# A perceiver layer on one core: second-block logits read from PSUM, constant matmuls before the first keys, another order of tokens and tail keys

**Profiler page.** One profiled execution on the slowest core, in us unless ns is written; L12 is line 12 of the kernel. 1 busy time (PEld: TensorE's weight loads), 2 busy tenths in 40 slices (PEclk: granted clock), 3 DMA queues, 4 the chain that ended last, 5 costly groups with the idle time before them and its releaser, 6 DMA issues.

```text
span 797.8 us, 15899 instructions
## 1 busy us (share of the span) xinstructions
PE 752.7 (94%) x5873; PEld 593.3 (74%) x5873; DVE 501.7 (63%) x921; ACT 329.0 (41%) x642; POOL 356.7 (45%) x445
## 2 busy tenths in 40 slices
PE   6989999999999999999999999899897779999997
PEld 5768888888888888888888888646653347887885
DVE  5823574565566466456457556748599986657564
ACT  5424434334235244244343323402454465545452
POOL 3824674664665656557457455400699200000000
PEclk9989999999999999999999999999999999999999
DMA  8321212012021111201201131200020013444442
GB/s 322 127 105 62 79 58 87 30 57 85 30 84 58 52 63 56 85 30 56 85 30 56 33 150 44 93 1 1 1 81 1 1 48 106 152 141 136 154 127 113
DMA packets 18099, 61.40 MB, mean 77 GB/s; under 512 B 2192, under 2 KB 4880, under 8 KB 15120
## 3 DMA queue, kind: packets, MB, share of 16 engines
q1 hardware_dynamic: 18064, 60.90, 22.3%
HBM read 58.80 MB, written 2.10 MB: 76 GB/s over the span
## 4 chain that ended last, share of the span: by engine, by line
PE 83%; DVE 11%; ACT 2%; issue 2%; DMA 1%; DVEq 0%; SPq 0%; ACTq 0%
PE bank L484 69%; PE bank L696 3%; PE bank L523 3%; PE bank L540 2%; DVE Pn L1161 1%; DVE p L1344 1%; PE bank L531 1%; DVE hqsq L1308 1%; DVE dq L1306 1%; DVE xres L1091 1%; DVE s L1342 1%; DVE m L1335 1%; DMA ctxs<-in_ctx 1%; DVE lg L1332 1%; DVE r L1072 1%
## 5 line engine op out<-in xcount | busy, mean ns | idle before, releaser
L484 PE MATMUL bank<-ctxT,wkT 128*128 128x512 f32 x768 | 187.9, 394 | 8.0 <-DVE ctxT L1115 7.6
L484 PE MATMUL bank<-wvT,ctxT 128*128 128x512 f32 x768 | 189.5, 396 | 0.0
L484 PEld LDWEIGHTS bank<-ctxT,wkT 128*128 128x128 f32 x768 | 141.1, 189 | 35.9 <-issue 8.3
L484 PEld LDWEIGHTS bank<-wvT,ctxT 128*128 128x128 f32 x768 | 140.8, 188 | 27.6
L393 POOL TENSOR_TENSOR ctxT<-ctxs,ctxT 128x2048 fp32r<-128x2048 f32 x15 | 69.0, 4603 | 98.2 <-ACT ctxT L858 98.2
L484 PE MATMUL bank<-xn3T,wT 128*128 128x512 f32 x384 | 93.8, 397 | 3.2 <-issue 3.2
L854 ACT COPY V<-bank 128x512 f32<-128x512 f32 x64 | 37.6, 587 | 134.2 <-PE bank L484 133.9
L1178 DVE COPY PT<-bank 128x512 f32<-128x512 f32 x64 | 43.8, 687 | 77.3 <-PE bank L523 77.3
L484 PEld LDWEIGHTS bank<-xn3T,wT 128*128 128x128 f32 x384 | 73.0, 191 | 20.4 <-issue 4.0
L917 ACT ACTIVATE Pn<-Pn,nmax 128x257 f32<-128x257 f32 x128 | 63.7, 499 | 51.5 <-DVE nmax L1166 51.5
L1161 DVE TENSOR_TENSOR Pn<-bank,biasmask 128x257 f32<-128x257 f32 x128 | 49.7, 420 | 53.0 <-PE bank L484 53.0
(11 more groups left out here) (152 smaller groups left out, 1015.9 us busy)
## 6 DMA issues: line engine op xcount, KB each, us to landing
ctxs<-in_ctx SPq DMA_DIRECT2D x15, 1024.0 KB, 4.8
w_int<-in_ffn_w SPq DMA_DIRECT2D x24, 512.0 KB, 3.6
w_scan<-in_ffn_w SPq DMA_DIRECT2D x16, 576.0 KB, 3.7
w_int<-in_ffn_w SPq DMA_DIRECT2D x24, 256.0 KB, 2.6
xres<-in_x_bt SPq DMA_DIRECT2D x2, 1024.0 KB, 11.0
xres<-in_x_tb SPq DMA_DIRECT2D x1, 2048.0 KB, 7.7
out<-xres SPq DMA_DIRECT2D x4, 512.0 KB, 3.1
masku<-in_mask SPq DMA_DIRECT2D x16, 64.2 KB, 4.3
```

Source lines behind the costliest of these rows:

```text
L484: ins = pe.matmul(dst, lhs(a), rhs(b), start=first and n == 0, stop=last and n == len(passes) - 1)
```

**Timings so far.**

| what | before |
|---|---|
| median of 3 runs | 799.33 us (798.84 to 800.98) |
| the profiled execution's own time | 799.51 us |
| span of its trace | 797.8 us |
| PE (TensorE) busy | 752.7 us, 94% |
| DVE (VectorE) busy | 501.7 us, 63% |
| POOL (GpSimd) busy | 356.7 us, 45% |
| ACT (ScalarE) busy | 329.0 us, 41% |
| POOL copies `qbd<-qT`, 32x128, L404 | mean 305 ns |
| chain that ended last | PE 83%, DVE 11%, ACT 2%, issue 2%, DMA 1% |

**Computes.**

```python
x = x + xattn(layernorm(x), ctx)     # 32 batches, 32 queries, 257 keys, 16 heads of 32; relative bias, mask
x = x + attn(layernorm(x))           # second block, below
x = x + ffn(layernorm(x))            # 512 -> 1536 -> 512, integer weights / 127, silu(gate) * up

# second block, q and k are the same projection, logits are negative squared distances
q = einsum('tbm,mhd->tbhd', x, q_weight)
q_sq = einsum('tbhd,tbhd->tbh', q, q)
squared_dist = q_sq[:, None] + q_sq[None, :] - 2.0 * einsum('tbhd,sbhd->tsbh', q, q)
attn_weights = softmax(-squared_dist / sqrt(32), axis=1)
A = einsum('mhd,nhd->hmn', q_weight, q_weight) / sqrt(32)
PXA = einsum('tsbh,sbhm->tbhm', attn_weights, einsum('tbm,hmn->tbhn', x, A))
out = einsum('tbhm,mhd->tbhd', PXA, v_weight).reshape(...) @ out_w.T + out_b
```

**Change tried.** The logits of the second block lose the add of the query's own norm, a constant along the axis of the softmax: maximum and subtraction read PSUM. `dq` moves from VectorE to GpSimd, and `q2bd` is cleared once and then filled with four copies of 32 partitions in place of four masked products. In the opening, twelve matmuls of the identity run before the first keys, the first context's loads are issued by ScalarE, GpSimd's first split of a context comes later, all query products of the first half run before the second half's turns, and the tail keys change banks with those turns.

```diff
-    Q_BANK = ((4, 5, 6, 7), (2, 3, 6, 7))
+    Q_BANK = ((4, 5, 6, 7), (6, 7, 2, 3))
 # SyncE -> ScalarE
-                sp.dma_start(ctxs[:, m, :], ctx_in[0, :, m, :]).then_inc(c0_in[m], 16)
+                act.dma_start(ctxs[:, m, :], ctx_in[0, :, m, :]).then_inc(c0_in[m], 16)
 # GpSimd, opening: in block_queries(0, True), after the queries' own splits
                 if before:
+                    split_ctx(1, 1)
...
-            split_ctx(1, 1)
-            pool.wait_ge(cx_lo, 1)
             pool.wait_ge(q_made, G)
             block_queries(0, True)
 # GpSimd, second block
+            for u in range(2):
+                ins = pool.memset(q2bd[:, u], 0.0)
...
-                for g in range(G):
-                    src = q2T[:, g, i * P:(i + 1) * P].rearrange("p (n s) -> p n s", n=4)
-                    ins = pool.tensor_tensor(q2bd[:, i % 2, g], src.unsqueeze(2).to_broadcast([P, 4, HG, Q32]),
-                                             hmask.unsqueeze(1).to_broadcast([P, 4, HG, Q32]), ALU.mult)
+                for r in range(HG):
+                    rows = slice(r * Q32, (r + 1) * Q32)
+                    ins = pool.tensor_copy(q2bd[rows, i % 2, :, :, r, :],
+                                           q2T[rows, :, i * P:(i + 1) * P].rearrange("p g (n s) -> p g n s", n=4))
                 ins.then_inc(q2bd_made, 1)
+                pool.wait_ge(sq_read, i + 1)
+                pool.tensor_tensor(dq[:, i % 2], qsq[:, i, :].unsqueeze(2).to_broadcast([P, H, Q32]),
+                                   eye32[:].unsqueeze(1).to_broadcast([P, H, Q32]), ALU.mult).then_inc(dq_made, 1)
 # TensorE
+            for _ in range(12):
+                pe.matmul(bank[7][:, 0:P], ident[:], ident[:], start=True, stop=True)
...
             for m in range(DC):
-                if m == DC - 1:
-                    for n in range(DC):
-                        turn_x(n)
                 pe.wait_ge(wv_lo, m + 1)
                 for i in range(4):
+                    if m == DC - 1 and i == 2:
+                        for n in range(DC):
+                            turn_x(n)
...
-            queries(0, 0)
-            queries(0, 1)
-            turn_x(4)
-            queries(0, 2)
-            turn_x(5)
-            queries(0, 3)
-            turn_x(6)
-            turn_x(7)
+            for k in range(DC):
+                queries(0, k)
+            for n in range(DC, 2 * DC):
+                turn_x(n)
 # VectorE, second block
-            def norms(i):
-                dve.wait_ge(sq_read, i + 1)
-                if i >= 2:
-                    dve.wait_ge(l_filled, i - 1)
-                dve.tensor_tensor(dq[:, i % 2], hs(qsq[:, i, :]), eye32[:].unsqueeze(1).to_broadcast([P, H, Q32]),
-                                  ALU.mult).then_inc(dq_made, 1)
-                link2(dve.tensor_scalar(hqsq[:, i % 2], qsq[:, i, :], -0.5, None, ALU.mult))
...
-                dve.tensor_tensor(lg[:], bank[i % 2][:].rearrange("p (h s) -> p h s", h=H), hs(hqsq[:, i % 2]),
-                                  ALU.add).then_inc(l_read, 1)
-                dve.wait_ge(l_read, i + 1)
-                link2(dve.tensor_reduce(m2[:], lg[:], AX.X, ALU.max))
-                dve.tensor_tensor(lg2[:], lg[:], hs(m2[:]), ALU.subtract).then_inc(l2_made, 1)
+                logits = bank[i % 2][:].rearrange("p (h s) -> p h s", h=H)
+                link2(dve.tensor_reduce(m2[:], logits, AX.X, ALU.max))
+                dve.tensor_tensor(lg2[:], logits, hs(m2[:]), ALU.subtract).then_inc(l2_made, 1)
```

More of the change, by code:

```diff
@@ L163, in perceiver_kernel @@
         R = Region(o_at, kt_at - o_at)
-        lg, lg2, e2, p2, p2T = (R.put(n, [P, H, Q32]) for n in ("lg", "lg2", "e2", "p2", "p2T"))
+        lg2, e2, p2, p2T = (R.put(n, [P, H, Q32]) for n in ("lg2", "e2", "p2", "p2T"))
         dq = R.put("dq", [P, 2, H, Q32])
@@ L168, in perceiver_kernel @@
         qsq = R.put("qsq", [P, NT, H])
-        hqsq = R.put("hqsq", [P, 2, H])
         m2, s2, rs2 = (R.put(n, [P, H]) for n in ("m2", "s2", "rs2"))
@@ L224, in perceiver_kernel @@
         qn_filled, qn_made = sem("qn_filled"), sem("qn_made")
-        dq_made, l_filled, l_read, e2_made, p2T_made, pbd_made = (
-            sem(n) for n in ("dq_made", "l_filled", "l_read", "e2_made", "p2T_made", "pbd_made"))
+        dq_made, l_filled, e2_made, p2T_made, pbd_made = (
+            sem(n) for n in ("dq_made", "l_filled", "e2_made", "p2T_made", "pbd_made"))
+        q2bd_zero = sem("q2bd_zero")
         l2_made = sem("l2_made")
@@ L440, in _ @@
             bias_made(0, True)
-            split_ctx(1, 1)
-            pool.wait_ge(cx_lo, 1)
             pool.wait_ge(q_made, G)
+            pool.wait_ge(bm_made, 2)
             block_queries(0, True)
@@ L462, in _ @@
                 pool.tensor_tensor(xres[:, i, :], xres[:, i, :], ob_bc[:], ALU.add).then_inc(xb_made, 1)
+            pool.wait_ge(s_biased, 8 * NPAIR)
+            for u in range(2):
+                ins = pool.memset(q2bd[:, u], 0.0)
+            ins.then_inc(q2bd_zero, 1)
             pool.wait_ge(r1_filled, NT)
             pool.memset(pbd[:], 0.0).then_inc(zero_made, 1)
+            pool.wait_ge(zero_made, 1)
+            pool.wait_ge(q2bd_zero, 1)
             for i in range(NT):
                 pool.wait_ge(q2_made, 4 * (i // 4) + 4)
+                if i >= 1:
+                    pool.wait_ge(dq_made, i)
                 if i >= 2:
                     pool.wait_ge(l_filled, i - 1)
-                for g in range(G):
-                    src = q2T[:, g, i * P:(i + 1) * P].rearrange("p (n s) -> p n s", n=4)
-                    ins = pool.tensor_tensor(q2bd[:, i % 2, g], src.unsqueeze(2).to_broadcast([P, 4, HG, Q32]),
-                                             hmask.unsqueeze(1).to_broadcast([P, 4, HG, Q32]), ALU.mult)
+                    pool.wait_ge(xb_made, NT + i)
+                for r in range(HG):
+                    rows = slice(r * Q32, (r + 1) * Q32)
+                    ins = pool.tensor_copy(q2bd[rows, i % 2, :, :, r, :],
+                                           q2T[rows, :, i * P:(i + 1) * P].rearrange("p g (n s) -> p g n s", n=4))
                 ins.then_inc(q2bd_made, 1)
+                pool.wait_ge(q2bd_made, i + 1)
+                pool.wait_ge(sq_read, i + 1)
+                pool.tensor_tensor(dq[:, i % 2], qsq[:, i, :].unsqueeze(2).to_broadcast([P, H, Q32]),
+                                   eye32[:].unsqueeze(1).to_broadcast([P, H, Q32]), ALU.mult).then_inc(dq_made, 1)
                 if i == 1:
@@ L584, in queries @@
                         elif g < 2:
-                            pe.wait_ge(xt_lo, DC + 3 + g)
+                            pe.wait_ge(q_made, 3 + g)
                         else:
-                            pe.wait_ge(q_made, g + 1)
+                            pe.wait_ge(xt_lo, DC + 1 + g)
                     ins = mm3(bank[Q_BANK[half][g]][:], lambda a: wqT[:, a, k, g * P:(g + 1) * P],
@@ L591, in queries @@
                         ins.then_inc(q_filled, 1)
-            pe.wait_ge(const_made, 2)
+            pe.wait_ge(const_made, 1)
+            for _ in range(12):
+                pe.matmul(bank[7][:, 0:P], ident[:], ident[:], start=True, stop=True)
             for m in range(DC):
@@ L624, in _ @@
             for n, w in enumerate((wkT, wvT)):
-                pe.wait_ge(xt_lo, DC + 1 + n)
+                pe.wait_ge(q_made, n + 1)
                 for m in range(DC):
                     for part in range(2):
-                        ins = pe.matmul(bank[n][:], ctailT[:, m].rearrange("p c b -> p (c b)"), w[:, part, m, :],
+                        ins = pe.matmul(bank[4 + n][:], ctailT[:, m].rearrange("p c b -> p (c b)"), w[:, part, m, :],
                                         start=m == 0 and part == 0, stop=m == DC - 1 and part == 1)
@@ L633, in _ @@
                 pe.wait_ge(tail_moved, n + 1)
-                pe.wait_ge(q_made, n + 1)
+                pe.wait_ge(xt_lo, DC + 1 + n)
                 for g in range(G):
-                    ins = pe.transpose(bank[4 + n][:, g * P:(g + 1) * P], tails[:, n, g * P:(g + 1) * P], ident[:])
+                    ins = pe.transpose(bank[n][:, g * P:(g + 1) * P], tails[:, n, g * P:(g + 1) * P], ident[:])
                 ins.then_inc(tail_turned, 1)
@@ L725, in logits2 @@
                 if i >= 2:
-                    pe.wait_ge(l_read, i - 1)
+                    pe.wait_ge(l2_made, i - 1)
                 L = bank[i % 2]
@@ L782, in turn_x3 @@
                     pe.wait_ge(qn_made, NT)
-                    pe.wait_ge(l_read, NT)
+                    pe.wait_ge(l2_made, NT)
                 else:
@@ L860, in _ @@
             for m in range(DC):
+                act.dma_start(ctxs[:, m, :], ctx_in[0, :, m, :]).then_inc(c0_in[m], 16)
+            for m in range(DC):
                 act.wait_ge(wk_in[m], 16)
@@ L889, in _ @@
             sqrt_(0, 1)
+            values_out(0, 0, 0, bank[4])
+            values_out(0, 0, 1, bank[5])
```

(29 more changed lines are left out.)

**After the run.** Run time went down by 2.6%.

| what | before | after |
|---|---|---|
| median | 800.15 us (798.84 to 801.35, 4 runs) | 779.53 us (777.11 to 780.41, 4 runs) |
| ratio, 95% interval | | 0.974 [0.971, 0.976] |
| span of the trace | 797.8 us | 777.8 us |
| DVE busy | 501.7 us | 473.6 us |
| POOL busy | 356.7 us | 342.5 us |

The account below looks back on a forecast made before the run. The prediction took TensorE, with one gap, to bound the opening and VectorE's chain the second block. From 799.3 us it took 7 for the opening and 11 for the second block, giving 781 us, range 775 to 789.

Parts of the forecast that it names:

- The second block, forecast 11 us: Second block: about 2.6 us saved a tile over four or five full tiles, less at both ends, some 11 us.
- 3.4 us a tile off VectorE: Second block: VectorE loses dq (1.01 us), hqsq (1.23), the separate add into lg and a 0.46 us wait, leaving about 6.6.
- the forecast tile: Second block: TensorE sets the pace with 7.4 us of own work, saving about 2.6 of the old tile's 10.0 us.
- the own work of TensorE was read as 7.4 us: Second block: TensorE is idle 2.61 of the old tile's 10.0 us, so its own work was taken as 7.4 us.
- GpSimd's copies, estimated at 0.6 us: Second block: four 32-partition copies at 0.6 us each replace products of 1.47 us; GpSimd falls from 7.2 to about 5.3.
- The forecast's strongest way to lose: GpSimd's copies cost as much as the products, stretching VectorE, and a new opening gap appears; chance of slower 0.02.
- the 803 us: Whole kernel: the time expected if the copies cost as much as the products and the opening gains a new gap.
- The opening, forecast 7 us: Opening: TensorE's gap closes, saving 4.2 us of waiting, about 2.4 of half clock and 0.3 at the first turn.
- the sum had 0.3: Opening: 0.3 us saved at the first turn, beside the waiting and the half clock.
- The step that failed: Opening: the constant matmuls should bring nothing, as the granted clock is already 1.00 when the first keys start.
- the two edits named for the gap: Opening: first half's query products put before the wait, and GpSimd's first context split moved off VectorE's small steps; gap closes.
- the move of the first loads to ScalarE: Opening: issuing the context loads from ScalarE's queue was held to be worth half a microsecond at most.

**Why the prediction was right, and where its sum was not.**

The forecast was 781 us in a range of 775 to 789; 779.53 us was measured. The main cause is the second block: VectorE set the pace there with about 10.0 us a tile and TensorE sets it now with 7.10, so that from its first logits to its last attention the block takes 58.58 us in place of 72.28, 13.7 of the 20.0 us. The rest is the opening, 9.0 us by the end of the pairs, less 3.2 us that the new clearing takes back.

**The second block, forecast 11 us.** The mechanism was right. VectorE was the limit, and once it was relieved TensorE became the limit: a tile takes 7.10 us, with no wait ahead of its attention. The forecast took 3.4 us a tile off VectorE and left it 6.6; by the rows its work fell by 4.0, from 10.0 to 6.0. It read each row as the instruction's own cost, but beside GpSimd VectorE was held: alone, `hqsq` took 0.16 us and not 1.23. And the subtraction was left out of the forecast: from PSUM it takes 0.69 us where from SBUF it took 1.50. Neither changed the forecast tile, which TensorE set. The size was 2.7 us too small. In full tiles 2.9 us are saved and not 2.6, since the own work of TensorE was read as 7.4 us, the old tile less its longest wait, and small waits were left in. Another 1.05 us comes before the first attention: the second tile's logits had waited 1.01 us for GpSimd's `q2bd`, which the forecast passed over.

**GpSimd's copies, estimated at 0.6 us.** They take 0.61 us, and GpSimd came to 4.9 us a tile (2.55 for the copies, 1.05 for `dq`, 1.28 for the residual add). The forecast said 5.3, though its own parts (2.4, 1.0 and 1.3) add up to 4.7. This term carried more than the text gave it. With VectorE's part of the change alone, and the products kept, GpSimd took 7.95 us a tile with hardly a pause, the block 65.5 us and the kernel 788.03 us; with the copies alone and VectorE's old work the block took 66.4 us and the kernel 788.77. Each half is worth 6 to 7 us and neither reaches 58.6. The forecast's strongest way to lose, GpSimd's copies as dear as the products, would thus have cost about half of the block's gain. Its figures do not follow from its rows: products, `dq` and residual add come to 8.2 us a tile, not 8.7, less than the 10.0 us of before, and no sum leads to the 803 us.

**The opening, forecast 7 us.** It gave 8.1 us at the first scores: 4.2 us of idle time and 2.4 us of half clock (12 matmuls and one turn that took 5.6 us and now take about 3.2) as forecast, and 1.36 us where the sum had 0.3. The step that failed is that the constant matmuls should bring nothing, since the granted clock was already 1.00 when the first keys start. Without the twelve matmuls of the identity, all else as after the change, the first keys took 13.93 us in place of 11.18, the first scores began 6.7 us and not 8.1 us ahead of the kernel before, and the kernel took 782.07 us in one run. That the keys were faster is what let TensorE do six more of the value products, 1.36 us, before the tokens were ready at 28.7 us. The forecast took the 1.00 for a measurement: the first record of the clock begins at 10.75 us in the kernel before, and the column shows 1.00 ahead of it because nothing is recorded. From 7.61 us to that record the keys start 0.43 us apart, behind it 0.23. With the constant matmuls the first record begins at 6.43 us, ahead of the first key. The Trainium skill, "TensorE: Matmul & The Clock Gate", Part 1, says that the array starts throttled by default and activity releases it; the rate of the first keys and the first records agree with that. What the move of the first loads to ScalarE brings was not tried alone.

Of the two edits named for the gap, one is enough. With the split of the context back beside VectorE's small steps, a VectorE instruction over 128x4 numbers again took 4.38 us, but TensorE had its query products to do meanwhile, the first scores began at 60.25 us and the kernel took 780.35 us in one run.

**What the sum lacked.** Copies into a block-diagonal operand need it cleared first. The clearing, two instructions of 3.55 us together, stands beside four normalising multiplies of VectorE in the last softmax, which took 2.84 us in place of 1.14; TensorE waited 1.70 us longer and ran its next eight matmuls in 5.23 us in place of 3.76. With the clearing moved 44 us later those three went back, but a 128x4 addition of VectorE then took 3.43 us and TensorE waited 3.18 us there; the kernel took 782.56 us, not less. The diff shows this clearing, and the prediction does not mention it.

So the total was near in part by luck, because three misses offset each other: +2.7 us in the block, +2.0 us in the opening and the pairs, -3.2 us for the clearing. Some 0.5 us behind the second block is not explained; the profiled execution before has a stretch of lower clock there (0.86 from 655 to 667 us), the one after has none.

**What to carry to other kernels.**

When an engine is relieved, work out the next limit from its own row before counting the gain: here the tile stopped at TensorE's 7.1 us, and with GpSimd's products kept, 7.95 us of work a tile, half of the gain was gone. A row of VectorE is not its own cost while GpSimd works: look for the same instruction where GpSimd is idle. When work moves to GpSimd, look at what VectorE does at that moment, for here a tiny VectorE step on the path, begun just behind a long GpSimd instruction, took nearly as long as that. Moving a wait is not removing it: look where TensorE next stands before VectorE. And count matmuls before trusting a clock column that no record stands behind.

**What was not expected of the hardware.**

GpSimd held some VectorE instructions that began just behind it for nearly all of its time, however small they were: a 128x4 step took 3.43 us beside a clearing of 3.56 us (two instructions), and 4.38 us beside a split of 4.62 us, against 0.17 us alone; a 128x16 step took 1.23 us beside GpSimd's products and 0.16 us alone. Reductions and reads of PSUM were not stretched: `m` and `lg2` from PSUM took 0.65 to 0.69 us in every tile, also with the products kept, where GpSimd hardly paused. The Trainium skill, "SBUF — State Buffer", Who interferes with whom, calls the port pair that the two engines share an exclusive lock; these durations agree.

The profile's clock column reads 1.00 until the first record of the clock, while the first keys after an idle start ran at 4 matmuls in 1.50 us, against 7 behind the constant matmuls. That stretch lasted 3.14 us in the kernel before and 5.94 us in the changed kernel without the constant matmuls; their keys then ran at the full rate from the first record on. A later idle stretch of 4.2 us, in the kernel before, was followed by a granted clock of 0.50, the 1.2 GHz level, in the records.
